# A routed feed-forward / attention / feed-forward block: down products in float32, eight y buffers, three chunks

**Trace summary.** How to read it: one execution, slowest core, us unless ns; L and a number is a source line. 1 busy time by engine, 2 the same in 40 slices (tenths; PEclk the granted TensorE clock), 3 DMA queues, 4 the chain that set the end, 5 groups by cost and what they waited for, 6 DMA issues and landing times.

```text
span 2262.7 us, 41585 instructions
## 1 busy us (share of the span) xinstructions
PE 1718.3 (76%) x12699; PEld 1285.7 (57%) x12699; DVE 1209.3 (53%) x3475; ACT 1100.1 (49%) x1751; POOL 1119.7 (49%) x1249
## 2 busy tenths in 40 slices
PE   6568787768898589898788888878887876676640
PEld 4345565546666466766566666656665755454420
DVE  6768676535554455556555645545665543431433
ACT  6335444236664267566566575555565533233310
POOL 2776775771215740646355426336455334712666
PEclk9779899879998899999999999889899998899955
DMA  9978898986449963656468646447577799999973
GB/s 323 379 214 209 268 251 249 274 205 146 102 105 237 270 170 96 177 142 175 107 161 234 164 125 182 125 109 186 173 208 192 169 248 238 266 232 217 255 229 115
DMA packets 634971, 448.61 MB, mean 198 GB/s; under 512 B 432759, under 2 KB 591630, under 8 KB 632718
## 3 DMA queue, kind: packets, MB, share of 16 engines
q1 hardware_dynamic: 585426, 311.65, 54.6%
q0 software_dynamic: 49152, 134.28, 19.6%
q10 hardware_dynamic: 188, 0.03, 0.0%
HBM read 135.16 MB, written 243.53 MB: 167 GB/s over the span
## 4 chain that ended last, share of the span: by engine, by line
POOL 25%; PE 23%; issue 15%; SPq 11%; DVE 11%; ACT 8%; DMA 5%; POOLq 0%; DVEq 0%; ACTq 0%
POOL yg L1349 12%; POOL xd L1335 11%; SPq L842 6%; PE bank L861 4%; PE bank L862 4%; PE bank L863 4%; PE bank L1046 3%; DVE xb L1561 2%; DMA yg<-yd,idx 2%; SPq L837 2%; SPq L848 2%; ACT soft L1238 1%; ACT L1200 1%; DVE sp_g L1532 1%; PE bank L1003 1%
## 5 line engine op out<-in xcount | busy, mean ns | idle before, releaser
L1335 POOL DMA_INDIRECT xd<-xs,idx x512 | 517.4, 1010 | 646.0 <-DVE idx L1483 453.2
L1349 POOL DMA_INDIRECT yg<-yd,idx x512 | 517.4, 1010 | 329.5 <-issue 147.8
L861 PE MATMUL bank<-xtp,gu_hi 128*128 128x256 f16 x1536 | 448.5, 292 | 158.0 <-DVE sp_g L1532 79.9
L862 PE MATMUL bank<-xtp,gu_hi 128*128 128x256 f16 x1536 | 447.7, 291 | 0.0
L863 PE MATMUL bank<-xtp,gu_lo 128*128 128x256 f16 x1536 | 446.8, 291 | 0.0
L1207 ACT ACTIVATE ybuf<-bank 128x512 f32<-128x512 f32 x384 | 228.3, 594 | 402.0 <-PE bank L1005 282.9
L1003 PE MATMUL bank<-dn_hi,h_hi 128*128 x768 | 222.4, 290 | 152.9 <-ACT ybuf L1207 136.7
L1532 DVE SCALAR_TENSOR_TENSOR sp_g<-bank,sp_g 128x512 f32<-128x512 f32 x256 | 176.6, 690 | 296.1 <-PE bank L863 155.5
L1561 DVE SCALAR_TENSOR_TENSOR xb<-yg,comb,xb 128x256 f32<-128x256 f32 x512 | 208.4, 478 | 187.4 <-DMA yg<-yd,idx 187.4
L861 PEld LDWEIGHTS bank<-xtp,gu_hi 128*128 x1536 | 159.4, 104 | 222.1 <-issue 193.6
L1537 DVE TENSOR_TENSOR h_lo<-sp_g,h_hi 128x512 f16<-128x512 f32 x256 | 175.7, 690 | 201.4 <-ACT h_hi L1194 198.6
(11 more groups left out here) (199 smaller groups left out, 3158.3 us busy)
## 6 DMA issues: line engine op xcount, KB each, us to landing
yd<-ybuf SPq DMA_DIRECT2D x384, 256.0 KB
xd<-zeros SPq DMA_DIRECT2D x128, 256.0 KB
xd<-yg SPq DMA_DIRECT2D x4, 4096.0 KB, 17.7
xr<-xb SPq DMA_DIRECT2D x32, 512.0 KB, 4.5
xb<-xr SPq DMA_DIRECT2D x32, 512.0 KB, 6.5
xb<-in_attn_x_dram SPq DMA_DIRECT2D x16, 512.0 KB, 5.6
xd<-xs,idx POOLq DMA_INDIRECT x512
yg<-yd,idx POOLq DMA_INDIRECT x512
```

The lines of the kernel that those rows point to most:

```text
L861: pe.matmul(out_ap, a_hi, b_hi, start=(i == 0), stop=False)
L862: pe.matmul(out_ap, a_hi, b_lo, start=False, stop=False)
L1335: pool.indirect_dma_start(out=xd[q % NC][:, :], out_offset=bass.IndirectOffsetOnAxis(ap=idx[:, r % SEQS, t, k:k + 1], axis=0), in_=xs[:, r ...
L1349: pool.indirect_dma_start(out=yg[:, half, t % 2, j].bitcast(U32), out_offset=None, in_=yd[q % NC][:, :], in_offset=bass.IndirectOffsetOnAx ...
```

**Old kernel.**

| what | before |
| --- | --- |
| time, median of 3 runs (lowest, highest) | 2261.39 us (2256.48, 2265.93) |
| the profiled execution's own time, its span | 2264.48 us, 2262.7 us |
| PE busy, share of the span | 1718.3 us, 76% |
| DVE, ACT, POOL busy | 1209.3, 1100.1, 1119.7 us |
| mean granted TensorE clock | 0.885 |
| PE busy in 975 to 1050 us, in 1950 to 2025 us (of 75 us each) | 68.76 us, 54.56 us |
| down matmuls in float16, start to start, in the timeline of a pair near 2122 us | 0.11 us |
| ACT waiting for stores of `ybuf` before an eviction, all through | 116.8 us |

**Reference program.**

```python
def ffn(x):                        # x: tokens x 256
    tidx, tw = route(x)            # four experts of each token, and their weights
    h  = silu(x @ gate_w[e].T) * (x @ up_w[e].T)       # 128 wide, for each expert e
    yo = h @ down_w[e].T                               # 128 -> 256
    routed = sum(tw * yo over the token's four experts)
    shared = silu(x @ sh_gate_w.T) * (x @ sh_up_w.T) @ sh_down_w.T
    return routed + shared

x = x + 0.5 * ffn(layernorm(x))
x = x + attention(layernorm(x))    # linear attention, gated, with projections
x = x + 0.5 * ffn(layernorm(x))    # same weights
```

**Modification.** The product `h` stays in float32 and is the factor of the down matmuls directly: the copies `h_hi` (ACT) and `h_lo` (DVE) go, the down weights are kept in one float32 tile, and three float16 matmuls become one float32 matmul. `ybuf` has eight buffers instead of four, the ring `xb` of sequences three instead of four. Chunks are 5, 6, 5, with 56, 64 and 56 tiles for each feed-forward. The zero blocks behind each expert's rows are issued in fours, each four a piece of its own; softplus is two pieces (exp, ln), `ot` two; the plan counts a price for table loads of ACT.

```diff
-CHUNKS = (3, 5, 5, 3)
+CHUNKS = (5, 6, 5)
-RING_X = 4
+RING_X = 3
-RING_Y = 4
+RING_Y = 8
+RING_H = 3
+SWITCH = 1.3
...
+            for e in range(0, E, 4):
+                piece("tails", (q, e), ("table_cols", q), ("zero_rows", 0), *[("next", "tails", (q, e - 4))] * (e > 0))
...
-        piece("h_hi", g, ("prod", g), *[freed] * (g > 2))
-        piece("h_lo", g, ("h_hi", g))
...
-            piece("down", (g, b), ("h_lo", g), *before, *[("down", (g, 0))] * b)
+            piece("down", (g, b), ("prod", g), *before, *[("down", (g, 0))] * b)
...
-        dn_hi = sb("dn_hi", [P, NE, D], F16)
-        dn_lo = sb("dn_lo", [P, NE, D], F16)
+        dn = sb("dn", [P, NE, D])
...
-        sp_g = sb("sp_g", [P, 2, TOK])
-        h_hi = sb("h_hi", [P, 3, TOK], F16)
-        h_lo = sb("h_lo", [P, 3, TOK], F16)
+        h = sb("h", [P, RING_H, TOK])
...
-                        pe.matmul(dst, h_hi[:, g % 3, c], w_hi, start=True, stop=False)
-                        pe.matmul(dst, h_hi[:, g % 3, c], w_lo, start=False, stop=False)
-                        last = pe.matmul(dst, h_lo[:, g % 3, c], w_hi, start=False, stop=True)
+                        w = dn[:, bass.ds(e, 1), :].rearrange("p e o -> p (e o)")
+                        last = pe.matmul(dst, h[:, g % RING_H, c], w, start=True, stop=True)
...
-                act.activation(h_hi[:, g % 3], sp_g[:, g % 2], ACT.Copy).then_inc(hi_done, 1)
...
-                dve.tensor_tensor(h_lo[:, g % 3], sp_g[:, g % 2], h_hi[:, g % 3], ALU.subtract).then_inc(lo_done, 1)
...
-            def softplus(n):
+            def exp(n):
...
+            def ln(n):
...
-            def ot_(n):
-                for b in range(2):
...
+            def ot_(key):
+                n, b = key
```

More of the change, by code:

```diff
@@ L77 @@
     WEIGHT = dict(
-        SP=dict(wload=0.5, load=0.5, store=0.5, zero_rows=1.0, tails=24.0, xload=2.6, ystore=0.5),
-        PE=dict(turn_w=0.9, small=0.4, turnR=1.2, logits=0.9, rank=0.4, turn_tab=0.5, gate=1.6, up=1.6, down=0.85,
+        SP=dict(wload=0.5, load=0.5, store=0.5, zero_rows=1.0, tails=6.0, xload=2.6, ystore=0.5),
+        PE=dict(turn_w=0.9, small=0.4, turnR=1.2, logits=0.9, rank=0.4, turn_tab=0.5, gate=1.6, up=1.6, down=0.95,
                 turnA=1.2, proj=3.0, second=4.0, gproj=1.6, kv=2.5, z=0.6, apply=2.2, regroup=1.2, out=6.0),
         ACT=dict(small_hi=0.6, w_hi=0.6, w_copy=0.6, norm=2.1, normA=2.1, xs_hi=1.05, xtf_hi=1.03, xtf_lo=1.03, sigmoid=0.9,
-                 silu=0.62, h_hi=0.63, yev=0.62, xta_hi=1.2, gelu=2.0, absolute=1.05, softplus=5.5, gate_gelu=1.9, ot=3.6),
+                 silu=0.62, yev=0.62, xta_hi=1.2, gelu=2.0, absolute=1.05, exp=2.1, ln=2.1, gate_gelu=1.9, ot=1.6),
         POOL=dict(rootR=1.7, rootA=1.7, scatter=5.1, gather=5.1),
         DVE=dict(small_lo=0.6, w_lo=0.69, group_p=0.5, stats=1.85, xs_lo=1.25, scores=0.8, groups=1.85, experts=2.3,
-                 slots=1.5, weights=2.2, table_cols=3.7, table=0.3, prod=0.7, h_lo=0.7, shared_sum=0.7, combine=3.3,
+                 slots=1.5, weights=2.2, table_cols=3.7, table=0.3, prod=0.7, shared_sum=0.7, combine=3.3,
                  statsA=1.85, xta_lo=1.4, add_bias=1.4, gate_bias=0.7, finish=1.25,
                  kv_mask=0.45, mix=3.0, gate_out=1.45, residual=1.4))
-    MOVES = dict(wload=0.8, load=1.6, store=1.6, zero_rows=14.0, tails=24.0, xload=2.9, ystore=0.85, scatter=1.7, gather=1.7)
+    MOVES = dict(wload=0.8, load=1.6, store=1.6, zero_rows=14.0, tails=6.0, xload=2.9, ystore=0.85, scatter=1.7, gather=1.7)
+    TABLE = dict(sigmoid=("exp", "gelu", "silu"), silu=("silu",), gelu=("gelu",), gate_gelu=("gelu",), exp=("exp",), ln=("ln",))
     RANK = dict(down=0, silu=0, yev=0, prod=0, rootR=0, rootA=0)
@@ L100 @@
                  gate_out=("apply", ("og_done",) * 2, lambda k, b: TT * k + 2 * b + 2),
-                 ot=("regroup", ("ot_done",) * 2, lambda k, b: 2 * k + b + 1),
                  residual=("out", ("x2_done",) * 2, lambda k, b: 2 * k + b + 1),
@@ L109, with __init__ @@
                  table=("turn_tab", ("tab_done",), lambda k, b: k + 1))
-    def __init__(self, n_weights, n_ffn, n_split):
+    def __init__(self, split, n_ffn):
         self.engine = {name: e for e, pieces in self.WEIGHT.items() for name in pieces}
@@ L114, in __init__ @@
         self.free = dict.fromkeys(self.WEIGHT, 0.0)
-        self.moved = 0.0
+        self.moved, self.table = 0.0, None
         self.steps, self.count, self.order, self.ended = [], Counter(), {}, {}
@@ L128, in __init__ @@
         self.pairs = sum(st["tiles"] for st in self.stage) // 2
-        self.n_weights, self.n_ffn, self.n_split = n_weights, n_ffn, n_split
+        self.split, self.n_weights, self.n_ffn = split, len(split), n_ffn
         self.lay_out()
@@ L172, in lay_out @@
             piece("turn_w", n, ("wload", n), *[("turn_w", n - 1)] * (n > 0), *[("group_p", n)] * pw)
-            if n < self.n_split:
+            if self.split[n]:
                 piece("w_hi", n, ("turn_w", n))
@@ L190, in lay_out @@
             piece("table", q, ("turn_tab", q))
-            piece("tails", q, ("table_cols", q), ("zero_rows", 0))
+            for e in range(0, E, 4):
+                piece("tails", (q, e), ("table_cols", q), ("zero_rows", 0), *[("next", "tails", (q, e - 4))] * (e > 0))
         for p in range(RING_P):
@@ L252, in attention_pieces @@
             piece("absolute", (n, i), ("add_bias", (n, i)), *[("out" if i else "regroup", n - 1)] * was, *[("absolute", (n, 0))] * i)
-            piece("finish", (n, i), ("softplus", n), *[("finish", (n, 0))] * i)
+            piece("finish", (n, i), ("ln", n), *[("finish", (n, 0))] * i)
             piece("gproj", (n, i), ("xta_lo", n), *[("gate_out", n - 1)] * was, *[("gproj", (n, 0))] * i)
             piece("gate_bias", (n, i), ("gproj", (n, i)))
-        piece("softplus", n, ("absolute", (n, 0)), ("absolute", (n, 1)))
+        piece("exp", n, ("absolute", (n, 0)), ("absolute", (n, 1)))
+        piece("ln", n, ("exp", n))
         piece("gate_gelu", n, ("gate_bias", (n, 0)), ("gate_bias", (n, 1)))
@@ L264, in attention_pieces @@
         piece("regroup", n, ("gate_out", n))
-        piece("ot", n, ("regroup", n))
-        piece("out", n, ("ot", n))
+        for b in range(2):
+            piece("ot", (n, b), ("regroup", n), *[("ot", (n, 0))] * b)
+        piece("out", n, ("ot", (n, 1)))
         piece("residual", n, ("out", n))
@@ L271, in xload_piece @@
         last = self.stage[q]["routings"][-1]
-        self.piece("xload", p, ("table", q), ("tails", q), ("scatter", (last, TT - 1)), ("zero_rows", q % NC),
+        self.piece("xload", p, ("table", q), ("tails", (q, E - 4)), ("scatter", (last, TT - 1)), ("zero_rows", q % NC),
                    *[("next", "xload", p - 1)] * (p > 0))
@@ L277, in unit_pieces @@
         piece, kind, i = self.piece, *unit[:2]
-        freed = self.h_freed_by.get(g - 3)
-        piece("silu", g, ("gate", g), *[("h_lo", g - 2)] * (g > 1))
+        freed = self.h_freed_by.get(g - RING_H)
+        piece("silu", g, ("gate", g), *[freed] * (g >= RING_H))
         piece("up", g, ("gate", g), *[("prod", g - 1)] * (g > 0))
         piece("prod", g, ("up", g), ("silu", g))
-        piece("h_hi", g, ("prod", g), *[freed] * (g > 2))
-        piece("h_lo", g, ("h_hi", g))
         piece("gate", g + 1, ("up", g), *[("silu", g + 1 - GATES)] * (g + 1 >= GATES))
@@ L307, in unit_for @@
         r, p = self.next_shared, self.next_pair
[L308 to L311, removed]
+        if r < 2 * SEQS and ("xtf_lo", r) in self.ended and ("xtf_hi", r) in self.ended and ("w_copy", 2) in self.ended:
+            best = max(at, self.ended["xtf_lo", r], self.ended["xtf_hi", r], self.ended["w_copy", 2]), ("shared", r, 0)
+        if p < self.pairs and ("xload", p) in self.ended and ("w_copy", self.n_ffn - 1) in self.ended:
+            start = max(at, self.ended["xload", p], self.ended["w_copy", self.n_ffn - 1])
             if best is None or start < best[0]:
@@ L329, in could_begin @@
         at = max(self.free[self.engine[name]], self.begin[p])
+        if name in self.TABLE and self.table not in self.TABLE[name]:
+            at += SWITCH
         if name in self.TAKES:
@@ L370, in put @@
             weight *= 2
+        if name in self.TABLE and self.table not in self.TABLE[name]:
+            self.table = self.TABLE[name][0]
         end = self.free[self.engine[name]] = at + weight
@@ L378, in put @@
             self.banks[p], self.idle = self.idle[:n], self.idle[n:]
-        if name in self.GIVES:
+        if name == "ot":
+            self.idle.append((self.banks["regroup", key[0]][key[1]][0], "ot_done", k + 1, landed))
+        elif name in self.GIVES:
             taker, sems, count = self.GIVES[name]
@@ L432, in macaron @@
         groups += [("at", a) for a in (K1, Q1, V, G)]
-        N_SPLIT = len(groups)
         groups += [("at2", a) for a in (K2, Q2)] + [("pw", 0)]
-        NG = len(groups)
-        plan = Plan(NG, N_FFN, N_SPLIT)
```

(73 more changed lines are left out.)

**Effect.** The kernel now needs 6.4% less time.

The changed kernel takes 2118.7 us (median of 10 runs, 2111.04 to 2127.85) against 2263.63 us of the kernel before (10 runs, 2256.48 to 2271.61): 145 us less, a ratio of 0.9364 with a 95% interval of 0.9342 to 0.9387. The profiled execution has a span of 2121.8 us.

The account below looks back on a forecast made before the run. Bounds in turn: scatters and routing, PE, then the DMA engines. Gains of 54 + 30 us (tiles) and 10 (`ybuf` waits), losses of about 30 (products) and 20 (gathers): some 45 us less, 2215 us, between 2140 and 2290.

Parts of the forecast that it names:

- Three limits follow one another: Whole run: scatters and routing to about 450 us, then PE, from about 1800 us DMA engines, 3.4 us a tile.
- Sixteen tiles fewer: Feed-forwards, 176 tiles instead of 192 each: up to 54 us gained at the end, about 30 us where PE limits.
- the forecast's own net for the chunks: New chunks: 54 and 30 us gained from fewer tiles, less 20 us lost in the last gathers.
- PE breaks even: Down products beside attention: float32 dearer by some 60 us, half hidden in shrinking waits; about 30 us lost in the sum.
- The first attention starts some 50 us later: Start of attention: 56 tiles instead of 40 come ahead; the pause near 700 us, waiting for the second chunk, goes.
- The waits on `ybuf`: Waits on the `ybuf` buffers: 10 us gained in the sum.
- 20 us lost in the last gathers: After the last tile: 80 gathers of about 1 us instead of 48 follow; counted as 20 us lost.
- the discount for gathers of the chunk ahead: Last gathers: before, gathers of the chunk ahead still ran then, so only 20 us counted lost.
- The way to the other side: Routing and attention chain held back 80 us more, 32 gathers cost in full: about 2300 us; slower by over 0.5%: 0.17.

**Why the prediction had the direction right and the size wrong.**

The forecast was 2215 us, between 2140 and 2290, some 45 us less than before; the measured 2118.7 us are 145 us less, below that range.

**The main cause.** The change is faster because the new order of the pieces leaves 26 fewer tiles (96 instead of 122; a tile is 256 rows of one expert) to the stretch behind attention, where nothing else hides them, and takes a pause out of attention. Three numbers make up the difference of the spans, 141 us. Attention, from the softplus of its first to that of its last sequence, ends 89 us earlier. The tiles behind it take 354 instead of 452 us. The gathers behind the last tile take 126 instead of 80 us.

The 89 us are 62 us of a later start, 98 us for the pause and 53 us in the other 14 intervals between sequences. What the 53 us come from isn't settled. Some 17 fewer tiles pass in these intervals, the granted clock beside attention rose from 0.92 to 0.95 (both mostly the upper level of 2.4 GHz), and PE's waits for evictions shrank; no run separates the three.

Behind attention a tile takes 3.7 us before and after, with the DMA engines full (a share of 0.94 and 0.99 up to the last eviction); beside attention, where their share is 0.62, it costs less: about 1.25 us, an estimate from two kernels with the same instructions, with 28 tiles moved. Other pairs of kernels give more, up to 3.5 us. What a tile left to the end costs in all is surer: in four kernels with the same instructions but for table loads (the changed one, and it with softplus and `ot` joined, with four y buffers, without the price for table loads) there was no pause, 96, 100, 110 and 124 tiles were left, and the spans were 2121.8, 2129.4, 2141.8 and 2180.9 us.

The largest single parts, by undoing them one at a time in the changed kernel: without the plan's price for table loads of ACT it took 2181.27 us (+63 us), with the same instructions and the same number of loads (102 and 104), but with 28 fewer tiles beside attention; with the float16 down products and six y buffers 2178.87 us (+60). The rest are smaller: the old chunks +30 us, four y buffers +24, softplus and `ot` joined +12 (the intervals of the ratios just overlap), zero blocks joined +11. The parts don't add up: with softplus, `ot` and zero blocks all joined and no table price the loss is 107 us, where the three runs alone sum to 86; and the float32 products put alone into the kernel before made it 47 us slower (2308.91 us), because the order then put off a routing for which GpSimd waited up to 152.0 us, and attention began at 680 us.

Point by point:

- *Three limits follow one another, the DMA engines the last of them.* Right. A tile at the end takes 3.7 us before and after; 3.4 us had been read from one stretch.
- *Sixteen tiles fewer in the second feed-forward are worth 54 us at the end, sixteen in the first 30 us.* The price of a tile nearly held, its number failed: 26 fewer were left, worth 98 us. How many tiles are left depends on how many the order places ahead of attention (59 to 116 in these kernels) and beside it (130 to 203), not only on how many there are. With the old chunks and their 32 tiles more the changed kernel lost 30 us in all, with the earlier start and the shorter tail that come with them; the forecast's own net for the chunks was 54 + 30 - 20 = 64 us.
- *PE breaks even: the float32 product is dearer, waits shrink.* A float32 product took 0.54 us (0.48 forecast), and PE's wait for evictions fell from 136.7 to 41.1 us. The forecast set a busy time against a start-to-start time of 0.33 us; counted as busy time, the float16 product of before took 0.45 us, so the float32 one is dearer by 0.09 us and not by 0.15. "Breaks even" as a price of the products failed: with the float16 ones and six y buffers put back the changed kernel lost 60 us, and the float32 ones alone cost the kernel before 47 us. In the second case that is the order's doing, as said above; in the first it is so in part.
- *The first attention starts some 50 us later, but its pause near 700 us goes.* Both happened, 62 us later and the pause of 173 instead of 75 us gone. The sum booked neither; the pause was worth 98 us, so 36 us of gain were left out. The reason given, the larger first chunk, did not hold: with the new chunks but the pieces joined and no price a pause came back (an interval of 175 us, after the fifth sequence), with the zero blocks alone joined one of 126 us, and with the old chunks in the changed kernel there was none (76 us at most). So in the changed kernel it is the zero blocks in fours that keep the pause away; alone in the kernel before they shortened it by 37 us.
- *The waits on `ybuf` are worth 10 us.* They fell from 116.8 to 14.5 us; with four buffers the changed kernel took 2142.97 us, 24 us more.
- *20 us lost in the last gathers.* It was 46 us. Behind the last eviction 90 gathers began, 51 before: the 80 of the last chunk and ten more, so the discount for gathers of the chunk ahead didn't come. And one follows the other after 1.25 us, not 1 us.
- *The way to the other side: with three buffers of `xb` the later start holds the attention chain back, and it takes 2300 us.* It didn't come: attention ended 89 us earlier. The ring of four wasn't put back in any run.
- *Not in the sum at all: the finer pieces and the price for table loads.* The sum puts them at nothing and gives no reason. Without them the changed kernel took 2226.14 us, 107 us more, with the same instructions but for eight table loads fewer. This omission is the step that failed most. That these 2226 us lie near the forecast is in part luck: that kernel has a pause again and leaves 122 tiles.

What stays open: why the price makes the order put more tiles beside attention wasn't traced in the plan. That it believes ACT slower there, and so sees more room for PE, is an argument, not shown. Nor is it settled how much of the 60 us of the float16 products is the copies themselves: that kernel has six y buffers instead of eight, and it also ran out of tiles for 150 us (one eviction from 1350 to 1500 us). And no run gave the plan a change that should mean nothing, such as another order of equal choices, so how far any new order moves the time isn't known; that the price helps because it is right, and not by a lucky order, isn't shown.

**What to carry to other kernels.**

Where a fixed order mixes a stretch limited by TensorE with one limited by the DMA engines, ask first how much work of the second kind is left when the first ends, and count it in both profiles; here the time rose with that count in kernels with the same instructions. In a kernel whose order is computed from weights, a weight or a price is a change like any other: without a price for the 1283 ns loads this one took 63 us more. Try a part in the order it will live in, for alone it can have the other sign.

**What the runs showed of the hardware.**

A table load of ACT takes 1283 ns in every profile, and in the timeline of after the next function starts right behind it:

```profile
1296.20 0.58 ACT L1207 ACTIVATE ybuf<-bank 128x512 f32<-128x512 f32 x1
1296.80 1.28 ACT L1200 ACT_TABLE_LOAD   x1
1298.10 0.60 ACT L1200 ACTIVATE h<-bank 128x512 f32<-128x512 f32 x1
```

1.9 us lie between the starts of the eviction and the SiLU, of which the eviction takes 0.58. The Trainium skill, page "ScalarE: Activation LUTs", section "What ACT_TABLE_LOAD costs", gives the same 1283 ns and a drain of some 1380 ns besides; no such gap shows here ahead of the load (0.02 us) or behind it (0.02 us), so for this kernel 1.3 us is the price.

The weight loads of the float32 down products take 195 ns each on average, those of the float16 ones before 102 ns; a product takes two of the former, where it took three of the latter.

A gather of `yd` holds GpSimd for 0.95 us, and the next begins 0.30 us later, 1.25 us from start to start (timeline of after, from 1996 us on).
